# A grouped state-space layer: the convolution reads PSUM, the gate's silu stays in PSUM, the norm weight joins the operand split, the weights' low parts are made on GpSimd, and the sums of squares are issued later

## The chip, the cores and the metric

One core of a Trainium2 chip runs the whole program. The metric is the device time of one execution in microseconds; for the kernel before, the median of three runs is 430.71 (426.34, 430.71, 431.4). The engines are TensorE (PE; its weight loads are PEld), VectorE (DVE), ScalarE (ACT), GpSimd (POOL) and SyncE (SP), which issues the DMA transfers.

## The reference, cut to what matters

Three residual layers on a 128 x 512 activation: cross attention to 2048 context rows, a Mamba2 layer, and a mixture of experts. The change is in the Mamba2 layer:

```python
proj = hidden_states @ in_proj_w.T                       # gate, xBC, dt
gate, xBC, dt = jnp.split(proj, [INTER, INTER + CONV_DIM], axis=-1)
conv = conv_general_dilated(xBC_t, conv_w, padding=[(K - 1, 0)], feature_group_count=CONV_DIM)
xBC = silu(conv + conv_b)                                # K = 4 taps along the 128 tokens
x, Bm, Cm = jnp.split(xBC, ...)
y = _ssd(x, Bm, Cm, D, dt, dt_bias)                      # one chunk of 128 tokens, 128 heads of 64; ends in + x * D
yg = y * silu(gate)
yg_g = yg.reshape(1, 128, 8, 1024)                       # 8 groups
rstd = rsqrt(mean(yg_g ** 2, axis=-1, keepdims=True) + 1e-5)
out = (yg_g * rstd) * norm_w
return out @ out_proj_w.T                                # 8192 -> 512
```

INTER is 8192, so each of the 8 groups has 1024 channels (8 blocks of 128) and 16 heads. All is float32.

## The kernel before, in words

The Mamba2 layer is worked through group by group, and each engine has its own program, in a fixed order written out by hand; semaphores (`wait_ge`, `then_inc`) join them. Channels lie on the partitions, tokens along a row. A *half* is four blocks of 128 channels, which is one PSUM bank of 512 columns.

For group g PE runs, in this order: the x projection `project(wx, 0)` into banks 0 and 1 (L1185); two segment matmuls (L1233; differences of cumulative sums for the decay, four heads each); the out projection of the group before, `out_proj(g - 1)` (L1221), in three passes that together stand for one float32 product: high operand by high weight, low operand by high weight, high operand by low weight. Between the first two passes stands the sum of squares over the partitions (L1203), between the last two the other two segment matmuls. Then for each half the convolved x is transposed (L1270) and that half of the gate is projected into bank 2 or 3 (L1185 with wg), and at the end come the 32 y matmuls (L1282) into banks 4 and 5. The y matmuls need VectorE's masked decays (`em`) and x times dt (`xdt`).

ScalarE copies each half of the x projection to SBUF (`pre`, L537) and makes the convolution's last tap with the bias into `xs` (L541, four instructions of 128 columns); clamps the segments (L582); takes the silu of the convolution (L546), the exps of the decays (L589, after a table load), the silu of the gate into `sg` (L621, after a table load); rounds the out projection's weights to fp32r as their high part (L565) and the normed operand as its high part (L571); and squares the gated y (L560) into `xd`.

VectorE adds the other three taps to `xs`: `conv` (L787), 12 instructions of 128 columns for each half, reading `pre`. It multiplies the exps by the masked B C products (L895), adds the finished group to the residual (`add_group`, L863), multiplies the transposed x by dt (`times_dt`, L869), forms the gated y (`gated`: L824 adds the D term to y out of PSUM, L827 multiplies by `sg`), one quarter of the weights' low part (`weights_low`, L846), the operand's low part (L839) and the sum of squares over the blocks (L833, which reads along the block index, 128 elements apart).

GpSimd multiplies the gated y by the norm weight into `yw` (`norm_weight`, L438), makes three quarters of the weights' low part (L444; in the last group VectorE makes all four), the D term (`skip_term`, L428), the group's rstd (L449), and copies the next group's convolution parameters to `cpar` (L418).

SP reloads three tiles of 2 MB per group, each when PE is done with it (`reload`): wx behind the x projection (L362), wo behind the out projection (L366), wg behind the gate (L372). ScalarE's weight copies of a group wait for wo (`ld_wo`).

ScalarE and VectorE do their work on group g - 1 (operand, square, gated, sums) and on group g (convolution, decays) in one pass of their loop body. `cpar` holds 8 parameters for each block: four taps, bias, D, norm weight.

## Time and profile before

| | |
|---|---|
| median of 3 runs | 430.71 us (426.34 to 431.4) |
| profiled execution | 428.09 us, span 426.3 us |
| PE busy | 395.2 us (93%) |
| VectorE busy | 323.5 us (76%) |
| ScalarE busy | 273.6 us (64%) |
| GpSimd busy | 114.6 us (27%) |
| granted TensorE clock | 0.996 |
| first y matmul of groups 0 and 7 | 192.95 us, 376.91 us |

The span is one execution as the hardware profiler recorded it, and the time is that execution's, a little longer than its span. A busy time counts an engine's instructions, without its waits. The stretch between the first y matmuls of two groups is one pass of the group loop.

### The profile page before, as it was taken

How to read it: one execution, taken by the hardware profiler on the slowest of the kernel's cores; microseconds unless marked ns; L12 is line 12 of the kernel's file. 1: busy time of each engine (PE TensorE's matmuls, PEld its weight loads, DVE VectorE, ACT ScalarE, POOL GpSimd, SP SyncE). 2: the span in 40 equal slices, each digit the busy share in tenths (PEclk: the TensorE clock that was granted, in tenths of full speed). 3: DMA queues.
4: the chain of work that ended last, by engine and by line, in shares of the span. 5: the costliest groups of instructions: out<-in, count | busy, mean ns of one | idle time of the engine just before them, and what ended most of it. 6: DMA issues, size and time to landing. Idle time of an engine off the chain costs nothing.

```text
span 426.3 us, 7917 instructions
## 1 busy us (share of the span) xinstructions
PE 395.2 (93%) x2694; PEld 277.4 (65%) x2705; DVE 323.5 (76%) x547; ACT 273.6 (64%) x462; POOL 114.6 (27%) x82
## 2 busy tenths in 40 slices
PE   8999998999999899999898999999999999968997
PEld 2669322222222249989687987878988788945775
DVE  1667787888882238987969788797878969998992
ACT  1231687787778406787696676867767787869512
POOL 1600100000000000016447273462834548431000
PEclk9999999999999989999999999999999999999999
DMA  8713599854500002785675757856577573540000
GB/s 289 311 32 57 113 377 328 308 166 140 144 2 1 2 0 72 284 350 198 221 285 211 276 198 240 308 209 244 195 295 287 197 247 151 196 198 0 2 0 25
DMA packets 12156, 76.27 MB, mean 179 GB/s; under 512 B 3832, under 2 KB 5240, under 8 KB 7144
## 3 DMA queue, kind: packets, MB, share of 16 engines
q1 hardware_dynamic: 12136, 76.01, 50.3%
q8 instruction: 12, 0.20, 0.2%
q14 instruction: 8, 0.07, 0.1%
HBM read 71.70 MB, written 0.36 MB: 169 GB/s over the span
## 4 chain that ended last, share of the span: by engine, by line
PE 40%; DVE 27%; issue 12%; ACT 10%; POOL 4%; DMA 3%; SPq 2%; DVEq 1%; ACTq 0%; POOLq 0%
DVE arena_b L787 9%; PE ps L1055 6%; PE ps L1316 6%; PE ps L1185 5%; PE ps L1021 5%; DVE arena_b L827 4%; PE ps L1044 4%; POOL arena_b L438 4%; PE ps L1009 3%; PE ps L976 2%; DVE arena_b L824 2%; ACT L589 2%; DMA arena_a<-in_ctx 2%; DVE arena_b L869 2%; DVE arena_b L895 2%
## 5 line engine op out<-in xcount | busy, mean ns | idle before, releaser
L707 DVE TENSOR_REDUCE small<-ps 128x1 f32<-128x1024 f32 x64 | 76.6, 1221 | 18.6 <-PE ps L1021 16.8
L515 ACT ACTIVATE arena_a<-ps 128x512 f32<-128x512 f32 x128 | 68.6, 601 | 16.8 <-PE ps L1044 15.9
L1185 PE MATMUL ps<-xT,wg 128*128 128x128 f32 x576 | 67.1, 275 | 0.0
L1185 PEld LDWEIGHTS ps<-xT,wg 128*128 128x128 f32 x576 | 65.7, 192 | 0.0
L444 POOL TENSOR_TENSOR wo_low<-wo,wo_high 128x1024 fp32r<-128x1024 f32 x21 | 55.9, 2678 | 30.4 <-ACT wo_high L565 30.4
L1185 PE MATMUL ps<-xT,wx 128*128 128x128 f32 x512 | 59.2, 276 | 0.0
L1185 PEld LDWEIGHTS ps<-xT,wx 128*128 128x128 f32 x512 | 57.8, 192 | 1.2 <-issue 1.2
L787 DVE SCALAR_TENSOR_TENSOR arena_b<-arena_b,cpar 128x128 f32<-128x128 f32 x168 | 46.1, 346 | 0.0
L1044 PE MATMUL ps<-arena_b 98*128 98x512 bf16 x128 | 41.1, 382 | 2.6 <-ACT arena_b L497 0.7
L1044 PEld LDWEIGHTS ps<-arena_b 98*128 98x128 bf16 x128 | 11.9, 96 | 43.8 <-ACT arena_a L515 30.2
L1021 PE MATMUL ps<-arena_b 96*128 96x512 bf16 x128 | 38.1, 380 | 1.3 <-DMA arena_b<-arena_b 1.2
L1055 PE MATMUL ps<-arena_a,arena_b 128*32 128x512 f32 x256 | 35.2, 604 | 0.1
L895 DVE TENSOR_TENSOR arena_b<-arena_b 128x512 f32<-128x512 f32 x32 | 22.0, 744 | 16.4 <-ACT arena_b L589 16.4
L565 ACT ACTIVATE wo_high<-wo 128x1024 fp32r<-128x1024 f32 x32 | 32.0, 1050 | 0.7 <-DMA wo<-in_wout 0.6
L839 DVE TENSOR_TENSOR yw_low<-arena_b,yw_high 128x512 fp32r<-128x512 f32 x16 | 31.4, 1960 | 1.2 <-ACT yw_high L571 0.5
L438 POOL TENSOR_TENSOR arena_b<-arena_b,par 128x512 f32<-128x512 f32 x16 | 23.6, 1472 | 17.1 <-DVE arena_b L827 17.1
L406 POOL COPY arena_b<-bc 128x256 f32<-128x256 f32 x8 | 3.1, 402 | 89.2 <-PE ps L1055 61.9
L571 ACT ACTIVATE yw_high<-arena_b 128x512 fp32r<-128x512 f32 x16 | 10.1, 631 | 24.5 <-POOL arena_b L438 24.5
L582 ACT ACTIVATE arena_b<-ps 128x512 f32<-128x512 f32 x32 | 17.5, 608 | 11.1 <-PE ps L1233 11.1
L428 POOL TENSOR_TENSOR arena_b<-arena_b,par 128x1024 f32<-128x1024 f32 x8 | 15.8, 1973 | 32.7 <-ACT arena_b L546 32.6
L1282 PE MATMUL ps<-arena_b 128*64 128x128 f32 x256 | 15.7, 276 | 8.6 <-DVE arena_b L869 8.6
L541 ACT ACTIVATE arena_b<-ps,cpar 128x128 f32<-128x128 f32 x56 | 21.4, 489 | 0.0
(159 smaller groups left out, 636.7 us busy)
## 6 DMA issues: line engine op xcount, KB each, us to landing
wx<-in_wx SPq DMA_DIRECT2D x8, 2048.0 KB, 7.9
wg<-in_wg SPq DMA_DIRECT2D x8, 2048.0 KB, 7.8
wo<-in_wout SPq DMA_DIRECT2D x8, 2048.0 KB, 7.7
we<-in_we SPq DMA_DIRECT2D x8, 1024.0 KB, 10.1
arena_a<-in_ctx SPq DMA_DIRECT2D x3, 1024.0 KB, 12.3
arena_b<-arena_b SPq DMA_DIRECT2D x42, 64.0 KB, 2.4
wg<-in_wbc SPq DMA_DIRECT2D x1, 2048.0 KB, 10.3
wo<-in_wbc SPq DMA_DIRECT2D x1, 2048.0 KB, 8.6
```

The lines of the kernel that those rows point to most:

```text
L438: pool.tensor_tensor(yw[:, at], yg[:, at], wcol.to_broadcast([P, HB, P]), ALU.mult).then_inc(yw_ready, 1)
L444: pool.tensor_tensor(wo_l[:, 2 * q:2 * q + 2], wo_v[:, 2 * q:2 * q + 2], wo_h[:, 2 * q:2 * q + 2], ALU.subtract).then_inc(wol_ready, 1)
L515: act.activation(pb[:, b % 8], ps[:, score_bank(s, b), :], ACT.Exp, scale=SCALE).then_inc(probs, 1)
L565: act.activation(wo_h[:, 2 * q:2 * q + 2], wo_v[:, 2 * q:2 * q + 2], ACT.Copy).then_inc(woh_ready, 1)
L707: dve.tensor_reduce(mx[:, c:c + 1], ps[:, 2 * (c % 2):2 * (c % 2) + 2, :], AX.XY, ALU.max).then_inc(row_maxed, 1)
L787: dve.scalar_tensor_tensor(xs[:, b], pre[:, b, k:k + P], cp[:, b, k:k + 1], xs[:, b], ALU.mult, ALU.add).then_inc(conv_step, 1)
L839: dve.tensor_tensor(yw_l[:, HB * h:HB * h + HB], yw[:, HB * h:HB * h + HB], yw_h[:, HB * h:HB * h + HB], ALU.subtract).then_inc(ywl_ready, 1)
L895: dve.tensor_tensor(em[:, c], em[:, c], cbm[:, bass.ds(g, 1)].to_broadcast([P, 4, P]), ALU.mult).then_inc(em_ready, 1)
L1021: last = pe.matmul(ps[:, 2 * (c % 2) + j, :], kq[0:KROWS, s, KCOLS + P * r:KCOLS + P * r + P], kq[0:KROWS, s, at:at + 512], start=True, st ...
L1044: pe.matmul(ps[:, score_bank(s, b), :], kq[0:KROWS + MROWS, s, P * b:P * b + P], kq[0:KROWS + MROWS, s, KCOLS:], start=True, stop=True).th ...
L1055: last = pe.matmul(ps[32 * j:32 * j + 32, 6, :], vw[:, s, 4 * grp + j], pb[:, (4 * grp + j) % 8], start=grp == 0, stop=grp == 3, tile_posi ...
L1185: last = pe.matmul(ps[:, banks + b // HB, P * (b % HB):P * (b % HB) + P], w[:, b, k], xT[:, k], start=k == 0, stop=k == KC - 1)
```

## The change: what it does

- The convolution reads the x projection where it lies in PSUM; the copy to `pre` and that tile are gone. Instead of a padded tile, tap k now works on the columns from `late` = 3 - k on. PE's first x and gate projections wait for the convolution (`conv_step`) instead of the taps.
- The silu of the gate is written back to its PSUM bank, and `gated` multiplies by it there. `sg` is gone; PE's next gate projection waits for the gated product.
- The norm weight is no longer a step of its own on GpSimd. `cpar` now carries the norm weight of the group before (`par` has one more entry), ScalarE makes the operand's high part as a copy with that scale, block by block, and VectorE the low part as (y x weight) - high, block by block.
- The square is written token by token (`sq`), so that VectorE's sum reads neighbouring elements and ScalarE's square reads elements 128 apart.
- All four quarters of the weights' low part are made on GpSimd; from the third on it waits for the operand's low part. In the last group GpSimd makes two quarters and VectorE two.
- VectorE sums the squares behind the convolution, and PE sums them over the partitions behind the first half of the gate. VectorE multiplies the first half by dt ahead of the decays and the second behind them, and the group's variance and addition come last.
- On ScalarE the square stands between the two halves' taps, the clamps of segments 2 and 3 behind the two silus, and in the last group the first expert's high part ahead of them.

```diff
@@ gpsimd
-                    pool.wait_ge(sqs_ready, g)
+                    pool.wait_ge(yg_ready, g * 2)            # skip_term
-            def group(g, first=False, last=False):
-                if not first:
-                    norm_weight(g - 1, first=isinstance(g, int) and g == 1)
+            def group(g, first=False):
                 if not first:
                     weights_low(g - 1, 1)
+                    pool.wait_ge(ywl_ready, g * 2)
                     weights_low(g - 1, 2)
+                    weights_low(g - 1, 3)
+                skip_term(g, first)
+                if not first:
+                    pool.wait_ge(conv_step, g * 24 + 72)
+                conv_params(g + 3)
+                if not first:
                     group_rstd(g - 1)
-                skip_term(g, first)
...
+                weights_low(g, 0)
@@ scalar
             def take(n, h, banks, cp):
                 act.wait_ge(proj_psum, n * 2 + h + 1)
-                act.activation(pre[:, HB * h:HB * h + HB, TAPS - 1:],
-                               ps[:, banks + h, :].rearrange("p (b n) -> p b n", b=HB),
-                               ACT.Copy).then_inc(pre_ready, 1)
                 for b in range(HB):
...
-                act.activation(xd, yg, ACT.Square).then_inc(sq_done, 1)
+                act.activation(sq, yg.rearrange("p b n -> p n b"), ACT.Square).then_inc(sq_done, 1)
             def operand_high(g):
+                act.wait_ge(cpar_set, g + 1)
                 for h in range(2):
-                    act.wait_ge(yw_ready, g * 2 + h + 1)
-                    act.activation(yw_h[:, HB * h:HB * h + HB], yw[:, HB * h:HB * h + HB],
-                                   ACT.Copy).then_inc(ywh_ready, 1)
+                    act.wait_ge(yg_ready, g * 2 + h + 1)
+                    for b in range(HB * h, HB * h + HB):
+                        last = act.activation(yw_h[:, b], yg[:, b], ACT.Copy, scale=cpar[:, b, 6:7])
+                    last.then_inc(ywh_ready, 1)
...
                 if not first:
                     operand_high(g - 1)
-                    square(g - 1)
-                    act.wait_ge(cpar_set, g)
                     act.wait_ge(xtok_psum, g * 2)
                     act.wait_ge(xd_ready, g)
-                    for h in range(2):
-                        take(g + 2, h, 0, cpar, free=g * 24 + (24 + 12 * (h + 1)))
-                        clamps(g, (2 * h, 2 * h + 1))
+                    take(g + 2, 0, 0, cpar)
+                    square(g - 1)
+                    take(g + 2, 1, 0, cpar)
+                    clamps(g, (0, 1))
                 else:
                     clamps(g, range(4), first=True)
+                if last:
+                    act.wait_ge(ld_we, 16 * (NE - SLOTS))
+                    expert_high(0)
                 for h in range(2):
                     silu(g + 2, h, xs)
...
+                if not first:
+                    clamps(g, (2, 3))
                 decays(g)
-                if not first:
-                    act.wait_ge(yg_ready, g * 2)
                 for h in range(2):
                     act.wait_ge(gate_psum, g * 2 + h + 1)
-                    act.activation(sg[:, HB * h:HB * h + HB],
-                                   ps[:, 2 + h, :].rearrange("p (b n) -> p b n", b=HB),
-                                   ACT.Silu).then_inc(sg_done, 1)
+                    act.activation(ps[:, 2 + h, :], ps[:, 2 + h, :], ACT.Silu).then_inc(sg_done, 1)
@@ vector
-                dve.wait_ge(pre_ready, n * 2 + h + 1)
+                dve.wait_ge(tap_done, n * 8 + HB * (h + 1))
                 for k in reversed(range(TAPS - 1)):
+                    late = TAPS - 1 - k
                     for j in range(HB):
                         b = HB * h + j
-                        if k == TAPS - 2:
-                            dve.wait_ge(tap_done, n * 8 + (b + 1))
-                        else:
+                        if k < TAPS - 2:
                             dve.wait_ge(conv_step, n * 24 + (12 * h + HB * (TAPS - 3 - k) + j + 1))
-                        dve.scalar_tensor_tensor(xs[:, b], pre[:, b, k:k + P], cp[:, b, k:k + 1],
-                                                 xs[:, b], ALU.mult, ALU.add).then_inc(conv_step, 1)
+                        dve.scalar_tensor_tensor(xs[:, b, late:], ps[:, banks + h, P * j:P * j + P - late],
+                                                 cp[:, b, k:k + 1], xs[:, b, late:],
+                                                 ALU.mult, ALU.add).then_inc(conv_step, 1)
...
-                    dve.tensor_tensor(yg[:, at], yg[:, at], sg[:, at], ALU.mult).then_inc(yg_ready, 1)
+                    dve.tensor_tensor(yg[:, at], yg[:, at], ps[:, 2 + h, :].rearrange("p (b n) -> p b n", b=HB),
+                                      ALU.mult).then_inc(yg_ready, 1)
...
-                dve.tensor_reduce(sqs[:], xd.rearrange("p b n -> p n b"), AX.X, ALU.add).then_inc(sqs_ready, 1)
+                dve.tensor_reduce(sqs[:], sq, AX.X, ALU.add).then_inc(sqs_ready, 1)
...
-                    dve.tensor_tensor(yw_l[:, HB * h:HB * h + HB], yw[:, HB * h:HB * h + HB],
-                                      yw_h[:, HB * h:HB * h + HB], ALU.subtract).then_inc(ywl_ready, 1)
+                    for b in range(HB * h, HB * h + HB):
+                        last = dve.scalar_tensor_tensor(yw_l[:, b], yg[:, b], cpar[:, b, 6:7], yw_h[:, b],
+                                                        ALU.mult, ALU.subtract)
+                    last.then_inc(ywl_ready, 1)
...
                     gated(g - 1, first=second)
-                    weights_low(g - 1, 3)
                     operand_low(g - 1)
-                    sum_squares(g - 1, first=second)
...
                     for h in range(2):
                         conv(g + 2, h, cpar)
-                    group_variance(g - 1)
+                    sum_squares(g - 1, first=second)
+                times_dt(g, (0,))
                 if last:
                     expert_low(0)
-                if first:
-                    times_dt(g)
                 for c in range(4):
                     dve.wait_ge(decay_done, g * 4 + c + 1)
...
+                times_dt(g, (1,))
                 if not first:
+                    group_variance(g - 1)
                     add_group(g - 1)
-                    times_dt(g)
...
-            weights_low(NG - 1, 0, wol_last, 0)
             gated(NG - 1)
-            weights_low(NG - 1, 1, wol_last, 1)
             operand_low(NG - 1)
             for q in (2, 3):
-                weights_low(NG - 1, q, wol_last, q)
+                weights_low(NG - 1, q)
             sum_squares(NG - 1)
@@ tensor
-                    if n == 1 and not last_group:
-                        sum_over_partitions()
...
                 if first:
-                    pe.wait_ge(tap_done, 16)
+                    pe.wait_ge(conv_step, 48)
                 else:
-                    pe.wait_ge(sg_done, g * 2)
+                    pe.wait_ge(yg_ready, g * 2)
                 project(wg, 2, gate_psum, halves)
...
                     if not first:
                         gates(g, halves=(h,))
+                        if h == 0:
+                            sum_over_partitions(g - 1)
```

## Rows read from the trace of the kernel before

**Rows 1.** Busy time by stretch: stretch, length, then PE, PEld, DVE, ACT, POOL.

```profile
192.95:220.29 27.34, 24.19 (x199) 21.99 (x199) 22.16 (x40) 20.05 (x34) 13.61 (x8) 1.00 0.65 233
...
272.41:298.31 25.90, 24.18 (x198) 21.98 (x199) 21.78 (x40) 19.07 (x33) 13.56 (x9) 1.00 0.67 245
...
349.74:376.91 27.17, 24.20 (x198) 21.97 (x199) 25.41 (x43) 22.29 (x36) 15.85 (x7) 1.00 0.56 213
```

**Rows 2.** Waits of PE from 192 to 380: us in total, times, longest.

```profile
PE ps L1282 <- DVE arena_b L869: 8.6, 7, 2.5
PE ps L1203 <- DVE sqs L833: 5.7, 7, 2.1
```

**Rows 3.** PE in order of time, one interval: start, us, work [idle before].

```profile
284.65 0.38 PE L1203 MATMUL ps<-small,sqs 128*128 128x1 f32 x2 [0.65 <-DVE sqs L833]
...
286.82 0.61 PE L1233 MATMUL ps<-csr,csl 128*128 128x512 bf16 x2
287.07 2.19 PE L1221 MATMUL ps<-wo_low,yw_high 128*128 128x512 f32 x8
...
289.54 3.74 PE L1185 MATMUL ps<-xT,wg 128*128 128x128 f32 x32
```

**Rows 4.** VectorE in order of time, the same interval.

```profile
273.55 0.69 DVE L824 TENSOR_TENSOR arena_b<-ps,arena_b 128x512 f32<-128x512 f32 x1 [1.20 <-PE ps L1282]
274.28 1.19 DVE L827 TENSOR_TENSOR arena_b<-arena_b 128x512 f32<-128x512 f32 x1
...
282.56 2.03 DVE L833 TENSOR_REDUCE sqs<-arena_b 128x128 f32<-128x1024 f32 x1
284.50 6.58 DVE L787 SCALAR_TENSOR_TENSOR arena_b<-arena_b,cpar 128x128 f32<-128x128 f32 x24
...
296.98 1.27 DVE L869 TENSOR_TENSOR arena_b<-ps,dt 128x512 f32<-128x512 f32 x2
```

**Rows 5.** ScalarE in order of time, the same interval.

```profile
272.85 2.94 ACT L565 ACTIVATE wo_high<-wo 128x1024 fp32r<-128x1024 f32 x3
...
279.88 1.04 ACT L560 ACTIVATE arena_b<-arena_b 128x1024 f32<-128x1024 f32 x1
...
281.31 1.50 ACT L541 ACTIVATE arena_b<-ps,cpar 128x128 f32<-128x128 f32 x4
282.68 1.10 ACT L582 ACTIVATE arena_b<-ps 128x512 f32<-128x512 f32 x2
...
291.77 1.28 ACT L589 ACT_TABLE_LOAD   x1
293.06 2.19 ACT L589 ACTIVATE arena_b<-arena_b 128x512 f32<-128x512 f32 x4
```

**Rows 6.** VectorE, 128 columns in the dt step; a contiguous reduce (page, costliest groups).

```profile
159.87 0.29 DVE L754 TENSOR_TENSOR arena_b<-ps,dtb 128x128 f32<-128x128 f32 x1 [1.25 <-PE ps L1178]
...
162.38 0.29 DVE L764 TENSOR_TENSOR arena_b<-arena_b 128x128 f32<-128x128 f32 x1
...
L707 DVE TENSOR_REDUCE small<-ps 128x1 f32<-128x1024 f32 x64 | 76.6, 1221 | 18.6 <-PE ps L1021 16.8
```

**Rows 7.** GpSimd in order of time, the same interval as rows 3.

```profile
272.54 2.38 POOL L444 TENSOR_TENSOR wo_low<-wo,wo_high 128x1024 fp32r<-128x1024 f32 x1 [4.39 <-ACT wo_high L565]
...
279.27 5.62 POOL L444 TENSOR_TENSOR wo_low<-wo,wo_high 128x1024 fp32r<-128x1024 f32 x2
```

**Rows 8.** The wout load: its issues (page, us to landing), one of them, one wait.

```profile
wo<-in_wout SPq DMA_DIRECT2D x8, 2048.0 KB, 7.7
...
289.44 0.33 SPq L366 DMA_DIRECT2D wo<-in_wout  x1
...
219.75 1.06 ACT L565 ACTIVATE wo_high<-wo 128x1024 fp32r<-128x1024 f32 x1 [0.58 <-DMA wo<-in_wout]
```

**Rows 9.** ScalarE in order of time behind the last y.

```profile
383.38 0.63 ACT L571 ACTIVATE yw_high<-arena_b 128x512 fp32r<-128x512 f32 x1 [1.96 <-POOL arena_b L438]
...
394.34 0.57 ACT L643 ACTIVATE yw_high<-ps 128x512 fp32r<-128x512 f32 x1
```

More of the change, by code:

```diff
@@ L469, in _ @@
                 group(g)
-            group(NG - 1, last=True)
-            norm_weight(NG - 1)
+            group(NG - 1)
+            weights_low(NG - 1, 1)
             group_rstd(NG - 1)
@@ L529, in _, with take @@
             act.activation(lnz, ez1, ACT.Ln).then_inc(dt_act, 1)
-            def take(n, h, banks, cp, free=None):
+            def take(n, h, banks, cp):
                 act.wait_ge(proj_psum, n * 2 + h + 1)
-                if free is not None:
-                    act.wait_ge(conv_step, free)
-                act.activation(pre[:, HB * h:HB * h + HB, TAPS - 1:],
-                               ps[:, banks + h, :].rearrange("p (b n) -> p b n", b=HB),
-                               ACT.Copy).then_inc(pre_ready, 1)
                 for b in range(HB):
@@ L600, in group @@
                     operand_high(g - 1)
-                    square(g - 1)
-                    act.wait_ge(cpar_set, g)
                     act.wait_ge(xtok_psum, g * 2)
                     act.wait_ge(xd_ready, g)
-                    for h in range(2):
-                        take(g + 2, h, 0, cpar, free=g * 24 + (24 + 12 * (h + 1)))
-                        clamps(g, (2 * h, 2 * h + 1))
+                    take(g + 2, 0, 0, cpar)
+                    square(g - 1)
+                    take(g + 2, 1, 0, cpar)
+                    clamps(g, (0, 1))
                 else:
                     clamps(g, range(4), first=True)
+                if last:
+                    act.wait_ge(ld_we, 16 * (NE - SLOTS))
+                    expert_high(0)
                 for h in range(2):
                     silu(g + 2, h, xs)
-                    if last and h == 0:
-                        act.wait_ge(ld_we, 16 * (NE - SLOTS))
-                        act.wait_ge(proj_psum, NG * 2 + 4)
-                        expert_high(0)
+                if not first:
+                    clamps(g, (2, 3))
                 decays(g)
-                if not first:
-                    act.wait_ge(yg_ready, g * 2)
                 for h in range(2):
                     act.wait_ge(gate_psum, g * 2 + h + 1)
-                    act.activation(sg[:, HB * h:HB * h + HB],
-                                   ps[:, 2 + h, :].rearrange("p (b n) -> p b n", b=HB),
-                                   ACT.Silu).then_inc(sg_done, 1)
+                    act.activation(ps[:, 2 + h, :], ps[:, 2 + h, :], ACT.Silu).then_inc(sg_done, 1)
                     if h == 0:
@@ L744, in _ @@
             layer_norm(1)
-            dve.memset(pre[:, :, 0:TAPS - 1], 0.0)
             take_transposed(1, 6)
@@ L863, in add_group, with times_dt @@
                 dve.scalar_tensor_tensor(res[:], ps[:, 6, :], grstd, res[:], ALU.mult, ALU.add).then_inc(o_added, 1)
-            def times_dt(g):
-                for h in range(2):
+            def times_dt(g, hs=(0, 1)):
+                for h in hs:
                     dve.wait_ge(xtok_psum, g * 2 + h + 1)
@@ L1200, in out_proj @@
                     pe.wait_ge(o_added, g)
-                def sum_over_partitions():
-                    pe.wait_ge(sqs_ready, g + 1)
-                    pe.matmul(ps[:, 7, 0:1], sqs[:], ones1, start=True, stop=True).then_inc(ss_psum, 1)
                 for n in range(3):
@@ L1224, in out_proj, with sum_over_partitions @@
                 last.then_inc(o_psum, 1)
-                if last_group:
-                    sum_over_partitions()
+            def sum_over_partitions(g):
+                pe.wait_ge(sqs_ready, g + 1)
+                pe.matmul(ps[:, 7, 0:1], sqs[:], ones1, start=True, stop=True).then_inc(ss_psum, 1)
             def segments(g, cs):
@@ L1246, in group @@
                 if first:
-                    pe.wait_ge(tap_done, 8)
+                    pe.wait_ge(conv_step, 24)
                 else:
@@ L1293, in _ @@
             out_proj(NG - 1, last_group=True)
+            sum_over_partitions(NG - 1)
             keep_warm(14, 2)
```

64 lines of the change are left out of this document (22 added, 42 removed).

## The prediction

> **What bounds the kernel now.** I read four views in this order. First the busy times stretch by stretch, cut at the first y matmul of each of the eight channel groups. The reader sees that seven intervals, one per group, fill 376.91 - 192.95 = 183.96 us, more than two fifths of the span, and that TensorE (PE) is busy 24.2 us in each of them whether the interval is 27.3, 25.9 or 27.2 us long [rows 1]. No other engine comes near 24.2 in a middle interval (VectorE 21.8, ScalarE 19.1, GpSimd 13.6 of 25.90). Seven times 24.2 is 169.4, so 14.6 us of the 183.96 are PE standing still. Then the waits of PE: 8.6 us before the y matmuls for VectorE's times-dt (L869), seven times, and 5.7 us before the sum over partitions (L1203) for VectorE's sum of squares (L833), seven times [rows 2]. Together 14.3: these two waits are all the idle there is, and they are what this change can take back in the loop. PE's own order then shows where they sit: the sum stands between the first and the second pass of the out projection, and y comes last [rows 3]. Last I followed who makes them late, VectorE and ScalarE in time order [rows 4, 5]: from y to y VectorE goes gated, weight low, operand low, sum of squares, convolution, masks, add, times dt with only short rests, and PE waits for it at both ends.
>
> **The change, part by part.** Times below count from the first y matmul of an interval (272.41 in the one shown); PE's path without waits is 24.2.
>
> The sum over partitions moves behind the first half of the gate. Its matmuls (0.24 us up to the next pass) still run, but the wait goes if the squares' sum is ready by then. PE reaches it at 293.28 - 0.9, or 20.0; I get it ready at 16 to 17 (below). Gain 0.65 in the interval shown, 5.7 in the loop [rows 2, 3].
>
> y then waits for masks and the second half of times-dt. I lay out the new chain with the old durations.
>
> The last pass of the out projection (287.07 + 2.19) ends 0.9 earlier than at 289.26 [rows 3] (the wait 0.65 and the sum 0.24 are gone from in front of it), at 16.0; SP issues the next wout load behind it (0.2, as at 289.44 now), and it lands 7.7 later [rows 8], at 23.9, just before the next y at 24.2. ScalarE's first weight copy waits for it, and the second gate silu stands behind that copy on ScalarE. So copy 1.0 (a third of 2.94 [rows 5]), silu 0.6: gate ready at 1.3, where now y's own result lets VectorE start at 1.14 [rows 4].
>
> Gated: two adds and two products. The add, one operand in PSUM, takes 0.69; the product, both in SBUF, 1.19 while GpSimd works; with its gate operand in PSUM I price it like the add [rows 4]: 4 x 0.71 = 2.85, end 4.15. VectorE's weight low is gone.
>
> ScalarE: three weight copies to 4.2, then operand high in eight pieces. A piece is like a tap, four in 1.50 [rows 5], about 0.34 each when queued (1.4 per half): 5.6 and 7.0. VectorE's operand low follows at 6.8 and 8.15, eight pieces at the convolution's pitch (6.58 / 24 = 0.274 [rows 4]). GpSimd's norm weight, which stood in this chain, is gone.
>
> Taps of half 0 end at 8.4 (no copy to SBUF before them), then the square, then taps of half 1, at 10.8 to 11.8. Convolution 24 x 0.274 = 6.6 from 8.45, second half not before 11.8: end at 15.1. The sum of squares comes behind it, 1.1 to 2.0, at 16.2 to 17.1. The price of a convolution step from PSUM isn't in the trace. The nearest rows are 128-wide two-operand steps of VectorE, 0.29 with one operand in PSUM and 0.29 with both in SBUF [rows 6]; I take no change, bounds 0.27 and 0.34.
>
> Silu of half 1 (priced like one clamp, 0.6) at 15.8, the two clamps moved behind it 1.1 (16.9), table load 1.28, four exps 2.19 [rows 5]: 20.4. The last mask, as wide as the add, ends 0.7 later, the second times-dt 0.65 after that: 21.8. The first times-dt has moved ahead of the masks and the add behind them; both leave the path. PE ends its gates at 24.2. **So y finds its operands 2.4 us early, and PE sets the interval.**
>
> What else is queued: the clamps of segments 0 and 1 end by 12.9, and PE wants them at 286.82 - 0.9, or 13.5 [rows 3]. GpSimd makes all four weight lows: the second by 6.1, the third only after operand low, at 8.2, then two at 2.81 as now [rows 7], ready at 13.9; the last pass needs the fourth at 15.4. If GpSimd were late there, PE would wait by that much. The wait for rstd now holds VectorE behind the second times-dt for about 0.8, and gated of the next group is queued behind it; it ends at 23.5, before y.
>
> **Sum.** Loop: 7 x 24.2 instead of 183.96, -14.6. Group 0: y starts there with no wait for VectorE (seven waits, eight groups [rows 2]); half of times-dt, 1.27 / 2 = 0.64 [rows 4], now stands behind the masks: +0.6, bounds 0 and 0.64. The longer last interval: VectorE has 3.6 us more in it than in the middle one (25.41 against 21.78 [rows 1]), an expert's two lows and one weight low of the same size. The weight low goes to GpSimd, so two thirds, 2.4, are left, which just fills the slack. Tail: ScalarE's last operand high ended at 384.01, 7.1 after y, and again ends at 7.0; behind it ScalarE runs square and expert copies without a gap up to the operand of the experts at 394.34 [rows 9], which PE waits for. So there the square's own price counts. It now reads with a stride of 128 elements. Its contiguous form takes 1.04 [rows 5]. VectorE's reduce with that stride takes 2.03, a contiguous one over as many elements 1.22 [rows 4, 6]. I take +1.0 on ScalarE, less 0.1 of slack: +0.9, bounds 0 and 1. VectorE's part of the tail comes out even: its reduce is shorter, operand high later. Edits priced at nothing: the wider parameter tile and the memset, which lie in earlier stages beside other work, and the parameters' reload on GpSimd, which runs behind the convolution while ScalarE takes its exps. Sum -14.6 + 0.6 + 0.9 = -13.1. The profiled run took 428.09, so 415.0; it lies 2.6 under the median 430.71 and inside the runs' 426.34 to 431.4. I forecast **416.5**, about midway between the sum on either basis (415.0 and 417.6).
>
> The Trainium skill, in "SBUF — State Buffer", section "Door 1: The DMA port swizzle", says SBUF pays for each crossing of a 16-byte line, so a stride of more than four fp32 costs. The two reduces above agree; for ScalarE no run here shows it, and without it the sum would be 0.9 lower.
>
> **Rivals.**
>
> A. PE stays ahead only in part. The 2.4 us of slack go to two prices at once: convolution steps from PSUM at the upper bound (24 x 0.065 = 1.6) and the wout load landing late (7.7 is a median, and a weight copy already waited for its load once, 0.58 us [rows 8]). A further 1 us late gives intervals of 25.2 or so and 416.5 + 7 = 423.5. For it: the load lands only 0.3 before y. Against: it needs both. Chance 0.17. The Trainium skill, in "VectorE: DVE Perf Modes", section "The TRN2 errata", lists a fixed 58 cycles for an SBUF source and 120 for a PSUM source, 65 ns more per step: by it the convolution is 1.6 us longer and the slack 0.8, the interval unchanged. The 0.29 and 0.29 speak against it.
>
> B. The idle moves and none is won: PE's waits at y and at the sum are replaced by one in the last pass for GpSimd's lows, 1.5 to 2 us per group, if its subtracts go from 2.8 to 4 us each beside VectorE. Time 428. Against: the convolution then reads only one operand from SBUF, and an add of that kind (0.69) wasn't slowed by a running subtract [rows 4, 7]. Chance 0.05.
>
> C. Slower: the convolution. Chained steps out of PSUM that cost 0.53 instead of 0.274 add 24 x 0.256 = 6.1 to the chain, 3.7 past the slack; the interval is then 27.9 instead of 26.3 on average, 430.7 + 11 = 442. It decides from 0.46 up (no gain), slower by 2% from 0.51. Against: both rows of 0.29. Chance 0.05.
>
> Forecast 0.73, own range 411 to 420.
>
> **How the numbers follow.** A measurement of this kernel tells 2%, 8.6 us, from no change: below 422.1 is faster, above 439.3 slower. The forecast case lies wholly below 422.1, A about a fifth below: 0.73 + 0.03 = 0.76 faster. B and the rest of A: 0.19. C: 0.05. Range: 411 (square at its old price, the runs' low end) to 424 (through A); left out are B, C and the edges.
>
> **What would show it.** Right: PE's intervals 24.2 to 24.5 with no wait at y or at the sum, and first weight copies on ScalarE that wait for wout instead. Each step: convolution steps still near 0.27 apart, products near 0.7, operand low near 1.1 per half, squares near 2.0, reduce near 1.2, experts' operand 18 to 18.5 after the last y. Wrong: PE waiting at y again (A or C, by the convolution's pitch), in the last pass for GpSimd (B), or a longer PE path than 24.2.

## The result and the profile after

The changed kernel takes 409.24 us (median of 4 runs, 408.79 to 411.38); the kernel before took 428.7 beside it (4 runs, 426.34 to 431.4). The ratio is 0.956, interval 0.951 to 0.960: 4.4% faster. The forecast was 416.5 with a range from 411: the sign and the mechanism came out, but the gain is larger, and the time lies 1.8 below that range. The profiled execution took 409.43 us, its span 407.6.

Busy time by stretch, cut at the first y matmul of each group, kernel after (columns as in [rows 1]):

```profile
191.79:215.61 23.82, 23.76 (x198) 22.00 (x199) 17.04 (x45) 19.93 (x36) 12.11 (x7) 1.00 0.74 267
263.23:287.05 23.82, 23.77 (x199) 22.00 (x199) 17.02 (x45) 19.85 (x36) 12.10 (x7) 1.00 0.73 265
334.68:358.49 23.81, 23.76 (x199) 21.99 (x199) 19.41 (x47) 22.09 (x38) 13.11 (x7) 1.00 0.54 200
```

The intervals of 27.3, 25.9 and 27.2 us are now all 23.8, and PE is busy in every part of them. VectorE's busy time in a middle interval fell from 21.8 to 17.0. The waits of the stretch from 190 to 360 (who waited for whom: us in total, times, longest) say the same; PE has one row left, in group 0, and the wait that the prediction foresaw has come up on ScalarE:

```profile
ACT wo_high L545 <- DMA wo<-in_wout: 14.3, 7, 2.6
...
PE ps L1251 <- DVE arena_b L846: 0.9, 1, 0.9
```

PE in order of time, the interval that answers to [rows 3]:

```profile
263.23 1.97 PE L1251 MATMUL ps<-arena_b 128*64 128x128 f32 x32
...
272.62 2.19 PE L1186 MATMUL ps<-wo_high,yw_high 128*128 128x512 f32 x8
274.66 1.99 PE L1186 MATMUL ps<-wo_high,yw_low 128*128 128x512 f32 x8
276.48 0.61 PE L1200 MATMUL ps<-csr,csl 128*128 128x512 bf16 x2
276.74 2.18 PE L1186 MATMUL ps<-wo_low,yw_high 128*128 128x512 f32 x8
...
279.19 3.74 PE L1158 MATMUL ps<-xT,wg 128*128 128x128 f32 x32
282.77 0.28 PE L1193 MATMUL ps<-small,sqs 128*128 128x1 f32 x2
282.91 0.64 PE L1237 MATMUL ps<-cst,arena_b 128*128 128x128 f32 x4
283.38 3.74 PE L1158 MATMUL ps<-xT,wg 128*128 128x128 f32 x32
287.05 0.66 PE L1251 MATMUL ps<-arena_b 128*64 128x128 f32 x8
```

No line carries a wait. The sum (L1193) stands between the two halves of the gate. VectorE, ScalarE and GpSimd in the same interval (to hold against [rows 4, 5, 7]):

```profile
264.61 0.69 DVE L798 TENSOR_TENSOR arena_b<-ps,arena_b 128x512 f32<-128x512 f32 x1 [2.39 <-ACT ps L601]
265.34 0.69 DVE L801 TENSOR_TENSOR arena_b<-arena_b,ps 128x512 f32<-128x512 f32 x1
...
268.56 2.30 DVE L815 SCALAR_TENSOR_TENSOR yw_low<-arena_b,cpar,yw_high 128x128 fp32r<-128x128 f32 x8 [1.21 <-ACT yw_high L553]
271.11 6.47 DVE L761 SCALAR_TENSOR_TENSOR arena_b<-ps,cpar,arena_b 128x127 f32<-128x127 f32 x24 [0.25 <-ACT arena_b L521]
277.50 1.21 DVE L808 TENSOR_REDUCE sqs<-arena_b 128x128 f32<-128x1024 f32 x1
...
283.75 0.68 DVE L846 TENSOR_TENSOR arena_b<-ps,dt 128x512 f32<-128x512 f32 x1
```

```profile
262.95 1.06 ACT L545 ACTIVATE wo_high<-wo 128x1024 fp32r<-128x1024 f32 x1 [2.02 <-DMA wo<-in_wout]
263.91 0.58 ACT L601 ACTIVATE ps<-ps 128x512 f32<-128x512 f32 x1
...
267.26 2.43 ACT L553 ACTIVATE yw_high<-arena_b,cpar 128x128 fp32r<-128x128 f32 x8
...
270.97 2.03 ACT L540 ACTIVATE arena_b<-arena_b 128x1024 f32<-128x1024 f32 x1
...
274.27 1.09 ACT L564 ACTIVATE arena_b<-ps 128x512 f32<-128x512 f32 x2
```

```profile
271.03 4.75 POOL L430 TENSOR_TENSOR wo_low<-wo,wo_high 128x1024 fp32r<-128x1024 f32 x2 [2.24 <-DVE yw_low L815]
```

The second times-dt ends at 284.43, 21.2 after the interval's y and 2.6 before the next; that time in hand is called slack below. GpSimd's subtracts (the weights' low parts) take 2.38 each, where two took 5.62 [rows 7]. Before, one of operand low's two wide instructions (128 x 512, both operands in SBUF) was still under way when each of the two began: these end at 279.86 and 282.64, the subtracts begin at 279.27 and 282.06. Now the third and the fourth start only when operand low is done.

**Where the 18.6 us of the profiled executions (span 426.27 to 407.64) came from:** 1.2 up to the first y (192.95 to 191.79), 17.3 from there to the last y (183.96 to 166.70), 0.2 behind it (49.36 to 49.15). The 1.2 is two things. 1.6 come back at 150 us, where the profiled execution of the kernel before ran four matmuls at half the clock. From the next matmul to y(0) the kernel after is 0.5 longer (154.15 to 192.95 is 38.80, 152.51 to 191.79 is 39.28), since y(0) now waits for the second half of times-dt. PE in order of time and the two microseconds around it, kernel before:

```profile
150.49 3.61 PE L1146 MATMUL ps<-arena_a,xT 128*128 128x512 f32 x4 [0.52 <-DVE xT L739]
```

```profile
150.40:152.40 2.00, 1.91 (x3) 0.88 (x4) 0.04 (x1) 0.00 (x0) 0.00 (x0) 0.50 0.00 0
```

and after:

```profile
150.47 1.98 PE L1119 MATMUL ps<-arena_a,xT 128*128 128x512 f32 x4 [0.52 <-DVE xT L717]
```

```profile
150.40:152.40 2.00, 1.93 (x4) 0.87 (x6) 0.02 (x1) 0.00 (x0) 0.00 (x0) 1.00 0.00 0
```

The same work, waiting 0.52 for the same thing, took 3.61 us at a granted clock of 0.50 (1.2 GHz) and 1.98 at 1.00 (2.4 GHz). It has nothing to do with the change: in the second profile of the kernel after (below) these four matmuls take 3.18 us.

### The profile page after: what moved, and what is told of

It is laid out like the page before. It is cut to its first block, busy times and chain, and to the rows that moved or that the text cites. A ratio compares the mean times of both kernels' runs of the same rounds, so it can differ in the third digit from the quotient of the medians.

```text
span 407.6 us, 7876 instructions
## 1 busy us (share of the span) xinstructions
PE 389.6 (96%) x2694; PEld 276.7 (68%) x2705; DVE 284.8 (70%) x585; ACT 279.7 (69%) x490; POOL 105.5 (26%) x76
## 4 chain that ended last, share of the span: by engine, by line
PE 78%; ACT 7%; DVE 5%; DMA 5%; issue 2%; SPq 2%; ACTq 0%; POOL 0%
PE ps L1158 28%; PE ps L1186 9%; PE ps L1028 6%; PE ps L1286 6%; PE ps L994 5%; PE ps L1017 4%; PE ps L982 4%; PE ps L1251 3%; PE ps L949 3%; DMA arena_a<-in_ctx 2%; DMA wo<-in_wout 2%; SPq L288 2%; DVE small L685 2%; PE ps L1200 2%; ACT arena_a L500 1%
## 5 line engine op out<-in xcount | busy, mean ns | idle before, releaser
L430 POOL TENSOR_TENSOR wo_low<-wo,wo_high 128x1024 fp32r<-128x1024 f32 x30 | 70.9, 2385 | 36.9 <-ACT wo_high L545 21.4
L761 DVE SCALAR_TENSOR_TENSOR arena_b<-ps,cpar,arena_b 128x127 f32<-128x127 f32 (+2 forms) x168 | 44.3, 339 | 2.9 <-ACT arena_b L521 2.6
L869 DVE TENSOR_TENSOR arena_b<-arena_b 128x512 f32<-128x512 f32 x32 | 20.0, 685 | 8.9 <-ACT arena_b L571 8.9
L815 DVE SCALAR_TENSOR_TENSOR yw_low<-arena_b,cpar,yw_high 128x128 fp32r<-128x128 f32 x64 | 18.4, 347 | 9.6 <-ACT yw_high L553 9.6
L798 DVE TENSOR_TENSOR arena_b<-ps,arena_b 128x512 f32<-128x512 f32 x16 | 11.0, 687 | 17.9 <-ACT ps L601 16.9
L761 DVE SCALAR_TENSOR_TENSOR arena_b<-ps,par,arena_b 128x127 f32<-128x127 f32 (+2 forms) x72 | 19.0, 340 | 2.0 <-ACT arena_b L521 1.9
L994 PEld LDWEIGHTS ps<-arena_b 96*128 96x128 bf16 x128 | 11.5, 98 | 12.9 <-issue 4.2
L553 ACT ACTIVATE yw_high<-arena_b,cpar 128x128 fp32r<-128x128 f32 x64 | 19.5, 387 | 0.0
## 6 DMA issues: line engine op xcount, KB each, us to landing
wg<-in_wbc SPq DMA_DIRECT2D x1, 2048.0 KB, 12.9
```

The lines of the kernel that those rows point to most:

```text
L430: pool.tensor_tensor(wo_l[:, 2 * q:2 * q + 2], wo_v[:, 2 * q:2 * q + 2], wo_h[:, 2 * q:2 * q + 2], ALU.subtract).then_inc(wol_ready, 1)
L761: dve.scalar_tensor_tensor(xs[:, b, late:], ps[:, banks + h, P * j:P * j + P - late], cp[:, b, k:k + 1], xs[:, b, late:], ALU.mult, ALU.ad ...
L994: last = pe.matmul(ps[:, 2 * (c % 2) + j, :], kq[0:KROWS, s, KCOLS + P * r:KCOLS + P * r + P], kq[0:KROWS, s, at:at + 512], start=True, st ...
```

## The experiments

Twelve runs, in three sets on three chips; each is compared with the kernel before on its own chip. "y to y" is the mean of the seven stretches from y to y in the profiled execution, 26.28 before and 23.81 after; where the text gives one for the middle stretches, 25.7 to 25.9 is its fellow before.

| kernel | median us | ratio to before (95% interval) | y to y, mean of seven |
|---|---|---|---|
| before + later sums | 434.5 | 1.011 (1.006 to 1.017) | 27.00 |
| before + convolution from PSUM | 426.65 | 0.997 (0.993 to 1.000) | 26.15 |
| before + both | 418.68 | 0.978 (0.970 to 0.986) | 24.72 |
| before + both + token-wise squares | 417.59 | 0.975 (0.970 to 0.980) | 24.66 |
| after, sums not later | 411.91 | 0.957 (0.951 to 0.962) | 23.94 |
| after, norm weight a step of GpSimd | 409.9 | 0.958 (0.952 to 0.963) | 23.81 |
| after, convolution from SBUF copies | 424.79 | 0.992 (0.987 to 0.996) | 25.87 |
| after, GpSimd without its wait | 419.57 | 0.980 (0.974 to 0.986) | 25.30 |
| after + one square | 416.4 | 0.966 (0.959 to 0.974) | 24.72 |
| after + two squares | 434.37 | 1.014 (1.009 to 1.020) | 27.23 |
| after, group 0 and tail mended | 407.37 | 0.953 (0.947 to 0.959) | 23.81 |
| after, once more | 411.16 | 0.959 (0.952 to 0.967) | 23.81 |

The theory from the trace: PE sets the interval, at 23.8, and the gain is its two waits with what they add to its busy time; of the edits, the later sums take the waits away. Its rival: VectorE's chain, and what GpSimd does beside it, decides.

### Later sums alone, on the kernel before

```diff
@@ vector
                     operand_low(g - 1)
-                    sum_squares(g - 1, first=second)
...
                         conv(g + 2, h, cpar)
-                    group_variance(g - 1)
+                    sum_squares(g - 1, first=second)
...
-                    add_group(g - 1)
                     times_dt(g)
+                    group_variance(g - 1)
+                    add_group(g - 1)
@@ tensor
+                        if h == 0:
+                            sum_over_partitions(g - 1)       # out of out_proj
```

(On GpSimd `group_rstd` moves behind the convolution's parameters.)

> The kernel before with one part of the change alone: the sums of squares issued later (VectorE's behind the convolution, TensorE's behind the first half of the gate, the group's variance and addition last). Theory 1, TensorE sets the interval as soon as the chain to y is 1 us shorter: the convolution starts 1.8 us earlier, the addition's 0.74 leaves the path, both waits of TensorE vanish, intervals of 23.8 to 24.1, some 15 to 17 us less than before (ratio 0.960 to 0.966). Rival, every part gave its share of the 19 us: this one at most a third, 5 to 7 us (ratio 0.984 to 0.988).

Measured: 434.5, slower by 6. VectorE and GpSimd in order of time, one interval:

```profile
278.97 4.32 DVE L840 TENSOR_TENSOR yw_low<-arena_b,yw_high 128x512 fp32r<-128x512 f32 x2
283.21 8.53 DVE L788 SCALAR_TENSOR_TENSOR arena_b<-arena_b,cpar 128x128 f32<-128x128 f32 x24
291.66 1.97 DVE L834 TENSOR_REDUCE sqs<-arena_b 128x128 f32<-128x1024 f32 x1
294.52 3.68 DVE L895 TENSOR_TENSOR arena_b<-arena_b 128x512 f32<-128x512 f32 x4 [0.90 <-ACT arena_b L590]
```

```profile
279.92 5.63 POOL L444 TENSOR_TENSOR wo_low<-wo,wo_high 128x1024 fp32r<-128x1024 f32 x2
293.89 1.92 POOL L428 TENSOR_TENSOR arena_b<-arena_b,par 128x1024 f32<-128x1024 f32 x1 [8.34 <-DVE sqs L834]
```

The sum of squares had been standing between the convolution and GpSimd's two subtracts. Without it the convolution starts while they run (they end at 285.55) and takes 8.53 instead of 6.58 [rows 4]. The D term, which waits for the sum, now falls beside the masks, and these take 3.68 us; in the kernel before, and where the D term doesn't wait for the sum (both edits and the token-wise squares, below), they take 2.54. PE's wait at the sum became a wait at the transposes (8.2 in all), that at y stayed (8.0). The theory fails as to the edit: the order of the sums by itself wins nothing. What the later expectations call theory 2 is read off these rows: a VectorE step with both operands in SBUF stands still while GpSimd runs a subtract.

### Convolution from PSUM alone

```diff
-                act.activation(pre[...], ps[:, banks + h, :]..., ACT.Copy).then_inc(pre_ready, 1)
...
-                        dve.scalar_tensor_tensor(xs[:, b], pre[:, b, k:k + P], cp[:, b, k:k + 1], xs[:, b], ...)
+                        dve.scalar_tensor_tensor(xs[:, b, late:], ps[:, banks + h, P * j:P * j + P - late], cp[:, b, k:k + 1], xs[:, b, late:], ...)
```

> The kernel before with the convolution out of PSUM alone. Theory 2 (it pays only where GpSimd's subtracts run beside it): in the kernel before a subtract covers just the first 0.4 us of the steps, and the copies that go are not what the convolution waits for: 0 to -3 us (ratio 0.993 to 1.0). Rival (the shorter steps and the missing copies are the gain themselves): -8 us or more.

Measured: 426.65, not told apart from no change; the 24 steps take 6.22, and a middle stretch 25.6. PE still waits at the sum (7.3 in all) and at y (6.2): as expected.

### Both

The two diffs above together.

> The kernel before with two parts together: the sums issued later and the convolution out of PSUM. Theory 2: the steps are back at 6.5 us beside GpSimd's subtracts, 2.0 less than with the sums alone, and the copies' 0.6 go: intervals of 24.2 to 24.8 instead of 26.9, 410 to 416 us (ratio 0.958 to 0.972). Rival (the sums part is a loss in itself because group variance, rstd and the addition now stand behind y's operands): 430 or more.

Measured: 418.68, 10 less than before, where the two alone give +6 and -1; 410 to 416 was expected, with middle stretches of 24.2 to 24.8, and these came out (24.57). Out of PSUM the steps don't slow down beside the subtracts:

```profile
297.21 4.32 DVE L832 TENSOR_TENSOR yw_low<-arena_b,yw_high 128x512 fp32r<-128x512 f32 x2
301.45 6.22 DVE L780 SCALAR_TENSOR_TENSOR arena_b<-ps,cpar,arena_b 128x127 f32<-128x127 f32 x24
307.61 1.95 DVE L826 TENSOR_REDUCE sqs<-arena_b 128x128 f32<-128x1024 f32 x1
310.45 3.68 DVE L887 TENSOR_TENSOR arena_b<-arena_b 128x512 f32<-128x512 f32 x4 [0.89 <-ACT arena_b L585]
```

8.53 became 6.22; 3.68 and 4.32, both with two operands in SBUF beside GpSimd, stayed, and y waits about 0.7.

### Both, and the squares token by token

```diff
+        sq = pre_s[:, 0:1024].rearrange("p (n b) -> p n b", b=GB)
-                    pool.wait_ge(sqs_ready, g)
+                    pool.wait_ge(yg_ready, g * 2)            # skip_term
-                act.activation(xd, yg, ACT.Square).then_inc(sq_done, 1)
+                act.activation(sq, yg.rearrange("p b n -> p n b"), ACT.Square).then_inc(sq_done, 1)
-                dve.tensor_reduce(sqs[:], xd.rearrange("p b n -> p n b"), AX.X, ALU.add)
+                dve.tensor_reduce(sqs[:], sq, AX.X, ALU.add)
```

> The kernel before with three parts: sums later, convolution out of PSUM, squares written token by token into a tile of their own, so that GpSimd's D term no longer waits for VectorE's sum. Theory 2: the D term runs before the masks instead of beside them, masks 2.5 instead of 3.7, the sum 1.2 instead of 1.95; the wait of 0.7 left at y goes, intervals of 23.8 to 23.9, 409 to 412 us (ratio 0.956 to 0.962). Rival (norm weight on GpSimd and VectorE's weight low hold the rest): 416 or more.

Measured: 417.59, as the rival of this expectation had it (416 or more). The sum takes 1.21, the masks 2.54, a middle stretch mostly 24.2, the first and the last 25.3 and 26.1; y still waits 0.3. Some 8 us to the kernel after remain, with the edits that are left: the gate's silu in PSUM, the norm weight, the lows on GpSimd with its wait, and the order of times-dt and the clamps. No run tells apart which of them bring it.

### After, with the sums not later

```diff
                     operand_low(g - 1)
+                    sum_squares(g - 1, first=second)
...
-                        if h == 0:
-                            sum_over_partitions(g - 1)
+                    if n == 1 and not last_group:
+                        sum_over_partitions(g)
```

(The square and group_rstd move back with it.)

> The changed kernel with that one part undone: square ahead of the taps, VectorE's sum ahead of the convolution, TensorE's between the first two passes. Theory 1: the chain to y grows by the 2.05 us of the square, under the slack of 2.6 that the changed trace shows, and TensorE finds the sum ready at 11.4 us into the interval: no change, 0 to +2 us. Rival: the part won TensorE's wait at the sum, so 5.7 us or more come back.

Measured: 411.91. PE doesn't wait at the sum any more, only three times at y (1.3 in all, 0.9 of it in group 0); the seven stretches are 0.9 longer together, as the theory expected. Once the operand chain is short, the sums' place costs next to nothing.

### After, with the norm weight as GpSimd's own step

```diff
+                    norm_weight(g - 1, ...)                  # POOL: yw = yg * norm weight
-                        last = act.activation(yw_h[:, b], yg[:, b], ACT.Copy, scale=cpar[:, b, 6:7])
+                    act.activation(yw_h[:, HB * h:HB * h + HB], yw[:, HB * h:HB * h + HB], ACT.Copy)
```

> The changed kernel with the norm weight as a step of its own on GpSimd again (operand high and low in two pieces each). Theory: the longer way is taken back by the shorter pieces on ScalarE, and what is left lies in the slack in front of y: 0 to +3 us. Rival (the fold is needed, because the operand's low part then stands still beside GpSimd): +5 us or more, with PE waiting at y.

Measured: 409.9, y to y 23.81: no change, as expected. This edit too wins nothing by itself once the others are in.

### After, with the convolution from SBUF copies

```diff
+                act.activation(pre[...], ps[:, banks + h, :]..., ACT.Copy).then_inc(pre_ready, 1)
-                        dve.scalar_tensor_tensor(xs[:, b, late:], ps[...], cp[:, b, k:k + 1], xs[:, b, late:],
+                        dve.scalar_tensor_tensor(xs[:, b], pre[:, b, k:k + P], cp[:, b, k:k + 1], xs[:, b],
```

> The changed kernel with the convolution reading SBUF again (copies of each half on ScalarE, both operands of a step in SBUF). Theory 2 (VectorE steps with two SBUF operands stand still while GpSimd runs a subtract, as in the run with the sums alone, where 2.3 us of overlap made 24 steps 8.53 instead of 6.58): here all 4.75 us of GpSimd's two subtracts lie beside the steps, they take 9 to 11 us, and with 0.5 to 1 for the copies the chain is 2 to 3 us past its slack: intervals of 24.5 to 26.5, +5 to +19 us. Rival (the order of the sums alone decides): within the slack, 0 to +2 us.

Measured: 424.79, that is 14 more than the kernel after on the same chip (411.16). VectorE and GpSimd, one interval:

```profile
305.04 10.14 DVE L770 SCALAR_TENSOR_TENSOR arena_b<-arena_b,cpar 128x128 f32<-128x128 f32 x24 [0.73 <-ACT arena_b L528]
```

```profile
304.47 4.78 POOL L432 TENSOR_TENSOR wo_low<-wo,wo_high 128x1024 fp32r<-128x1024 f32 x2 [2.24 <-DVE yw_low L824]
```

10.14 against 6.47 out of PSUM; GpSimd isn't slowed (4.78 against 4.75), VectorE is. Step by step only the first two of the 24 are:

```profile
305.04 1.97 DVE L770 SCALAR_TENSOR_TENSOR arena_b<-arena_b,cpar 128x128 f32<-128x128 f32 x1 [0.73 <-ACT arena_b L528]
...
306.93 2.48 DVE L770 SCALAR_TENSOR_TENSOR arena_b<-arena_b,cpar 128x128 f32<-128x128 f32 x1
```

They end at 307.01 and 309.41, each 0.15 behind the end of a subtract (306.86 and 309.26); the other 22 take 0.34 each, one every 0.26, as in the kernel before. So a step that meets a running subtract stands until that one ends, and a single step gets in before the next subtract. PE waits again at y (0.9) and at the transposes (0.7). Here the rival is right: VectorE's chain decides.

### After, without GpSimd's wait for the operand's low part

```diff
                     weights_low(g - 1, 1)
-                    pool.wait_ge(ywl_ready, g * 2)
                     weights_low(g - 1, 2)
```

> The changed kernel without GpSimd's wait for the operand's low part ahead of its third subtract. Theory 2: operand low (two SBUF operands) runs into that subtract and takes 4 to 5 us instead of 2.3; the convolution starts 1.5 to 2.5 later, just inside the slack in front of y: 0 to +3 us. Rival (no collision): operand low stays at 2.3 and the time too.

```profile
273.60 6.46 DVE L814 SCALAR_TENSOR_TENSOR yw_low<-arena_b,cpar,yw_high 128x128 fp32r<-128x128 f32 x8 [1.20 <-ACT yw_high L552]
```

```profile
269.13 9.47 POOL L430 TENSOR_TENSOR wo_low<-wo,wo_high 128x1024 fp32r<-128x1024 f32 x4 [0.53 <-ACT wo_high L544]
```

Measured: 419.57, some 10 more; 0 to +3 was expected. The eight pieces took 6.46 instead of 2.30: the second and the third stood 2.44 and 2.48 until a subtract ended. The wait on GpSimd makes the kernel faster.

### After, with one and with two more squares on ScalarE

```diff
+                    for n in range(1):                       # range(2) in the second kernel
+                        act.activation(spare[n], yg.rearrange("p b n -> p n b"), ACT.Square)
                     take(g + 2, 0, 0, cpar)
                     square(g - 1)
```

> The changed kernel with one more strided square of 2.03 us on ScalarE ahead of the taps in each of the groups 1 to 7, written to a spare tile. Theory 1 (TensorE bound, 2.6 us of slack): intervals stay at 23.8, 0 to +1 us. Rival (the chain through ScalarE sets the interval and TensorE's idle is hidden in its busy time): +2.03 x 7 = +14 us.

> The same with two more squares, 4.06 us. Theory 1: 4.06 - 2.6 = 1.5 past the slack, seven times, +9 to +11 us, TensorE waiting at y again; and if the 0.4 us by which its busy time per interval fell (24.18 to 23.76) is what a matmul group shows when its queue runs dry ahead of a wait, busy time rises by 0.1 to 0.2 with that one wait. Rival (chain bound): +28 us; busy time unchanged at 23.76.

Each adds 2.03 us of ScalarE ahead of the taps, against a slack of 2.6 at y. Measured: 416.4 with one, 434.37 with two, that is 5 to 7 and 23 to 25 more than the kernel after; neither the theory nor the rival had these. PE, one interval of each (one square, then two), and the clock of the third pass in the second:

```profile
280.72 0.88 PE L1203 MATMUL ps<-csr,csl 128*128 128x512 bf16 x2 [0.18 <-ACT arena_b L565]
```

```profile
289.59 1.10 PE L1203 MATMUL ps<-csr,csl 128*128 128x512 bf16 x2 [2.14 <-ACT arena_b L565]
290.13 3.59 PE L1189 MATMUL ps<-wo_low,yw_high 128*128 128x512 f32 x8
```

```profile
285.40:289.60 4.20, 2.06 (x11) 1.36 (x9) 3.68 (x14) 4.20 (x8) 1.19 (x1) 1.00 0.93 386
...
290.10:293.60 3.50, 3.50 (x11) 2.72 (x11) 3.28 (x10) 1.76 (x4) 0.49 (x1) 0.57 0.04 14
```

What ran out first wasn't y. PE waits for the clamps of segments 0 and 1 (2.8 in all with one square, 16.5 with two). In the kernel after these end at 275.36 and PE takes them at 276.48: a slack of 1.1, and 2.03 - 1.1 is the 0.9 by which the intervals grew on average (0.6 to 1.4). The expectation had looked at y alone; the prediction had listed this point (ready at 12.9, wanted at 13.5).

With two squares PE stands 2 to 3 us in each out projection, and the intervals grew by 3.4 and not by 0.9 + 2.03 = 2.9. In three of the seven the granted clock fell; in the one shown it was 1.00 up to the wait and 0.57 in the stretch of the third pass, which took 3.59 instead of 2.18. The four without a fall grew by 2.9 on average. Their waits were as long (2.13 to 3.11 against 2.14 to 2.46 in the three), so what brought the falls about stays open.

### The best version

```diff
-                times_dt(g, (0,))
+                times_dt(g, (0, 1) if first else (0,))       # group 0: both ahead of the masks
...
-            for p in (4, 5):
-                expert_high(p)
+            expert_high(4)
             act.wait_ge(xt_psum, 3)
             act.activation(x_h, ...)                         # the experts' operand
+            expert_high(5)
```

> The changed kernel with two edits of order: in group 0 both halves of times-dt again ahead of the masks, and behind the last group ScalarE takes the experts' operand between the fifth and the sixth expert's high part instead of behind both. Theory (TensorE is the path and these are two of its last waits): 0.6 to 0.9 less at the first y and 1.1 less in front of the experts, 1.7 to 2.0 us less than the changed kernel. Rival (something else is ready no earlier there): no difference.

> The changed kernel once more, beside the others of this call: 409.2, as before.

Measured: 407.37 (406.36 to 410.69) against 411.16 (408.03 to 414.4) of the kernel after beside it. By the traces y(0) waits 0.21 instead of 0.89, and the experts' first pass starts 17.17 behind the last y instead of 18.31 (it had waited 1.09 for its operand): 1.8 together. The runs lie on that side, but their intervals (0.947 to 0.959, 0.952 to 0.967) overlap, so the runs alone don't tell the two apart.

## Why the prediction was right in kind and too high

**Which waits would go: right.** Both waits of PE [rows 2] are gone, and no new one came in the loop. ScalarE waits for the wout load instead, seven times, as laid out, and it costs nothing: gate ready 1.26 after y (1.3 said), gated done at 4.12 (4.15).

**The prices: right, most within 0.15.** Product out of PSUM 0.69 (0.7), operand low 1.15 per half (1.1), convolution 6.47 (6.6), strided square 2.03 (1.04 + 1.0), contiguous sum 1.21 (1.1 to 2.0). Too dear: operand high 2.43 (2.8) and GpSimd's subtracts 2.38 (2.81). The slack at y is 2.6 (2.4 said). The errata table of the Trainium skill ("VectorE: DVE Perf Modes", "The TRN2 errata") lists 120 fixed cycles for a PSUM source and 58 for SBUF; the 65 ns per step estimated from them don't show: 24 steps take 6.2 to 6.5 us out of PSUM, up to three columns narrower, and 6.58 out of SBUF.

**The step that failed: "PE's path without waits is 24.2".** It is 23.8, and over seven intervals this makes 2.7 us of the miss: the loop gave 17.3 where 14.6 were forecast. The 24.2 was PE's busy time in intervals with two waits, and a part of that busy time belongs to the waits. Before and after show it, start by start. Two more lines of the kernel before, from the interval of [rows 3]:

```profile
281.80 2.20 PE L1221 MATMUL ps<-wo_high,yw_high 128*128 128x512 f32 x8
...
284.89 2.08 PE L1221 MATMUL ps<-wo_high,yw_low 128*128 128x512 f32 x8
```

The first out-projection pass is charged 2.20 ahead of a wait (281.80 to 284.00, with 0.65 idle to 284.65 [rows 3]), but only 2.04 when the next pass follows at once (272.62 to 274.66); the sum holds the next pass up by 0.24 before (284.65 to 284.89) and 0.14 after; the pass behind it runs 2.18 before (284.89 to 287.07), 2.08 after; the last gate block with a wait behind it is 3.74, without 3.67. 0.16 + 0.10 + 0.10 + 0.07 is the 0.43. The runs vary it: PE is busy 23.76 per interval with no wait (after), 23.82 with one at y (before + both), 24.08 with y and the transposes (convolution from SBUF copies), 24.18 with y and the sum (before), 24.37 with y and the transposes, each longer (before + later sums), though the matmuls are the same. It is 23.85 with no wait but with the sum between the two passes (after, sums not later):

```profile
279.86 0.28 PE L1194 MATMUL ps<-small,sqs 128*128 128x1 f32 x2
280.00 2.07 PE L1187 MATMUL ps<-wo_high,yw_low 128*128 128x512 f32 x8
...
282.16 2.18 PE L1187 MATMUL ps<-wo_low,yw_high 128*128 128x512 f32 x8
```

There the sum holds the pass up by 0.14 only, but the pass still runs 2.16. So of the 0.43 some 0.33 went with the waits, and 0.1 with the sum's place between two passes, which the edit changed too. The Trainium skill ("TensorE: Matmul & The Clock Gate", "Step-by-step: what each phase is for") says that a matmul's drain hides behind the fill of the next, and that one alone can't hide it; the 0.16 points the same way.

**The tail term, +0.9: it is -0.2.** The square cost what it was priced at (2.07 here), but operand high, at 0.30 a piece and not 0.34, ended 6.24 behind the last y and not 7.0. The copy that makes the experts' operand starts at 17.6 (18 to 18.5 said; 17.4 before), and their first pass at 18.3, 0.1 earlier than before: the pass started 0.40 behind the end of that copy before (394.91 to 395.31) and starts 0.14 behind it now (376.66 to 376.80), so the slack there was 0.3 and not the 0.1 of the sum. ScalarE and PE behind the last y at 358.49:

```profile
362.30 2.43 ACT L553 ACTIVATE yw_high<-arena_b,cpar 128x128 fp32r<-128x128 f32 x8
...
376.09 0.57 ACT L621 ACTIVATE yw_high<-ps 128x512 fp32r<-128x512 f32 x1
```

```profile
376.80 1.17 PE L1286 MATMUL ps<-we_high_x,yw_high 128*128 128x512 f32 x4 [1.09 <-ACT yw_high L621]
```

**Group 0, +0.6: right** (0.5). **The base:** the execution that the sum stood on held 1.6 us of half clock at 150 us, which the execution after happened not to have. Loop 2.7, tail 1.1, clock 1.6, group 0 0.1 are 5.5 of the 5.6 between 415.0 and 409.43. With the loop right the sum would have been 412.3, still inside the range; it took the tail and the clock as well to bring the time below 411, and the clock is the luck of one execution. The range's low end of 411 took in a cheaper square; a bound below for PE's path, which the prediction treated as read and not as an estimate, was missing.

**The rivals.** None came: no wait at y (A, C), none for GpSimd (B). But the collision behind B was worth more than its 0.05 says. The prediction used it only as a reason why GpSimd would not be late. The runs show that two edits, priced there as a copy saved and as a wait added, are what keeps VectorE away from it: undone singly from the full version they cost 14 and 10 us, while the two edits that looked like the substance, the later sums and the norm weight, cost 3 or less and nothing. Only the one that cost 14 was timed on the same chip as the kernel after; for the others the size rests on the stretches from y to y, each 1.49 longer without the wait, 0.13 without the later sums and the same with the norm weight as a step.

## What to carry to other kernels

An engine's busy time between waits is no floor for it without them: on TensorE, compare starts; here two waits that went gave 0.33 us per interval beyond their idle time. Before moving work on VectorE, lay its instructions with two SBUF operands against GpSimd's busy stretches; an operand left in PSUM, or a wait on GpSimd, can be worth more than the instructions it saves. And take slack at every point where the critical engine picks something up, not only at the last one.

## What the runs showed of the hardware

- A VectorE instruction with both data operands in SBUF stands still beside a GpSimd subtract until that subtract ends: single steps took 1.97 and 2.48 instead of 0.34 (convolution from SBUF copies), 2.44 and 2.48 (GpSimd without its wait). In sum, 8 pieces took 6.46 instead of 2.30, and 24 convolution steps 8.53 and 10.14 instead of 6.58. GpSimd's subtracts took 2.4, 2.8 and 2.4 us each in these three. With one of the two operands in PSUM next to nothing is lost (6.22, 6.47). The Trainium skill ("SBUF — State Buffer", "Who interferes with whom") has this rule; the sizes are this case's.
- The granted clock was 0.50 from 150.5 to 153.5 us in the kernel before, behind waits of 0.81 and 0.52, and not in the first profile of the kernel after, behind the same two; in the second profile of the kernel after it came at the same place (0.50 from 151.5 to 154.5). What brings it about stays open. With two squares more it fell in three of seven out projections, at waits of 2.14 to 2.46, and not in the other four, at waits of 2.13 to 3.11.
- ScalarE reading 1024 elements 128 apart takes 2.03, in order 1.04; eight copies of 128 columns with a scale, one behind the other, take 2.43.
